# Last history slots weighed by one fused operation each, layer 1's last tile spread over four PSUM banks, its batch moments joined in one aggregation, reciprocal square roots in one step, and the ranks of the batch's own rows kept in PSUM

**Trace summary.** How to read it: one execution, slowest core, us unless ns; L and a number is a source line. 1 busy time by engine, 2 the same in 40 slices (tenths; PEclk the granted TensorE clock), 3 DMA queues, 4 the chain that set the end, 5 groups by cost and what they waited for, 6 DMA issues and landing times.

```text
span 754.6 us, 13818 instructions
## 1 busy us (share of the span) xinstructions
PE 573.8 (76%) x3161; PEld 458.5 (61%) x3161; DVE 511.3 (68%) x1339; ACT 344.0 (46%) x879; POOL 499.6 (66%) x580
## 2 busy tenths in 40 slices
PE   3475677576767676858676886877848989999998
PEld 3462556355546463636454664756627988888888
DVE  8674747484747565655838567575565799998477
ACT  4032344334424252525343443433525778786276
POOL 7677777777777777777777777777774534800055
PEclk9887687868777887867896978968759999999999
DMA  6312111111111111111111111111111000000000
GB/s 206 116 53 53 52 54 52 54 49 53 50 53 53 53 50 53 54 53 50 50 53 53 53 52 54 52 52 53 50 53 36 1 1 2 0 1 1 0 1 1
DMA packets 17229, 34.51 MB, mean 46 GB/s; under 512 B 8104, under 2 KB 8400, under 8 KB 17168
## 3 DMA queue, kind: packets, MB, share of 16 engines
q0 software_dynamic: 14208, 29.13, 13.9%
q1 hardware_dynamic: 2960, 4.67, 1.9%
HBM read 33.76 MB, written 0.01 MB: 45 GB/s over the span
## 4 chain that ended last, share of the span: by engine, by line
DMA 37%; PE 24%; issue 16%; POOL 11%; DVE 7%; ACT 2%; POOLq 1%; ACTq 1%; DVEq 1%
DMA rows<-in_L_rec_user_table_dram,slot_idx 37%; PE ps L1604 13%; POOL rows L525 11%; PE ps L1439 2%; PE ps L1528 2%; PE ps L1619 1%; PE ps L1688 1%; ACT scaled L1253 1%; DVE prod L839 1%; PE ps L1699 1%; DVE stats L1133 1%; DVE work L845 1%; PE ps L1488 1%; PE ps L1681 1%; ACTq L1253 0%
## 5 line engine op out<-in xcount | busy, mean ns | idle before, releaser
L525 POOL DMA_INDIRECT rows<-in_L_rec_user_table_dram,slot_idx x432 | 420.3, 973 | 134.0 <-issue 73.5
L1528 PE MATMUL ps<-scaled,ident 128*128 (+1 forms) x204 | 138.4, 767 | 124.5 <-ACT scaled L1253 124.5
L1253 ACT ACTIVATE scaled<-rows,work (+1 forms) x408 | 130.8, 398 | 137.5 <-DVE work L849 125.2
L839 DVE TENSOR_TENSOR prod<-rows,ps 128x512 f32<-128x512 f32 x122 | 83.5, 684 | 150.5 <-POOLq L532 146.9
L1528 PEld LDWEIGHTS ps<-scaled,ident 128*128 128x128 f32 x204 | 37.0, 227 | 166.5 <-issue 155.9
L1604 PE MATMUL ps<-h,w 128*128 128x256 f32 (+1 forms) x576 | 113.3, 356 | 1.0 <-DVE h L1069 1.0
L1604 PEld LDWEIGHTS ps<-h,w 128*128 128x128 f32 x576 | 99.6, 190 | 12.8 <-issue 1.2
L845 DVE TENSOR_REDUCE work<-prod 128x512 f32 (+1 forms) x122 | 83.7, 686 | 9.7
L1439 PEld LDWEIGHTS ps<-wide,h 128*128 128x128 f32 x512 | 79.1, 240 | 13.5 <-issue 13.5
L1439 PE MATMUL ps<-wide,h 128*128 128x104 f32 x512 | 79.1, 322 | 1.1 <-DVE h L716 1.1
L1499 PEld LDWEIGHTS ps<-both_T,w 128*128 128x128 f32 x512 | 62.0, 192 | 13.9 <-issue 13.9
(11 more groups left out here) (234 smaller groups left out, 925.8 us busy)
## 6 DMA issues: line engine op xcount, KB each, us to landing
rows<-in_L_rec_user_table_dram,slot_idx POOLq DMA_INDIRECT x432, 2.5
w<-in_L_rec_W_dram SPq DMA_DIRECT2D x1, 2048.0 KB, 16.0
w<-in_L_rec_W_dram SPq DMA_DIRECT2D x1, 1536.0 KB, 8.4
h<-in_r_history_users_dram SPq DMA_DIRECT2D x2, 400.0 KB, 3.5
wide<-in_L_rec_user_table_dram,own_idx POOLq DMA_INDIRECT x5, 6.3
wide<-in_L_rec_item_table_dram,own_idx POOLq DMA_INDIRECT x5, 6.5
last_row<-in_L_rec_user_table_dram SPq DMA_DIRECT2D x1, 64.0 KB
last_item<-in_L_rec_item_table_dram SPq DMA_DIRECT2D x1, 64.0 KB
```

The costliest lines, as they stand in the source:

```text
L525: nc.gpsimd.indirect_dma_start(rows[:, s, :], None, user_table, bass.IndirectOffsetOnAxis(slot_idx[:, s:s + 1], 0)).then_inc(landed[s], 16)
L839: nc.vector.tensor_tensor(prod[:, :, :], rows[:, at, :], user_now.unsqueeze(1).to_broadcast([P, GROUP, D]), ALU.mult).then_inc(multiplied, 1)
L1253: sc = nc.scalar.activation(to, rows_flat[:, bass.ds(at + j * D, D)], ACT.Copy, scale=score[:, bass.ds(pair + j, 1)])
L1528: mm = nc.tensor.matmul(ps[:, 1, :], ident[:, :], scaled[:, bass.ds(at, GROUP * D)], start=first, stop=False, skip_group_check=True)
```

**Old kernel.**

| what | value |
|---|---|
| device time, 3 runs | 758.15, 758.2, 753.25 us; median 758.15 |
| profiled execution, its own time | 756.38 us |
| span of its trace | 754.6 us |
| busy: TensorE, VectorE, ScalarE, GpSimd | 76%, 68%, 46%, 66% |
| mean granted TensorE clock | 0.837 of full |
| stream of gathers (first issue to last) | 24.24 to 576.3 us of the trace |
| gathers of the stream | 432; 941 / 947 / 1616 ns (min / median / max) |
| idle time of GpSimd before them | 134.0 us in all |
| one chunk of 256 in the later chunks | 14.7 us from one product to the next |

**Reference program.**

```python
items_emb = item_table[items]                    # (2048, 128)
user_emb = user_table[users]                     # (2048, 128)
hist_emb = user_table[history_users]             # (2048, 100, 128)
scores = jnp.einsum('bhd,bd->bh', hist_emb, user_emb)
user_his_emb = jnp.einsum('bh,bhd->bd', scores, hist_emb)
x = jnp.concatenate([items_emb, user_his_emb, user_emb], axis=1)
x = _dice(_batchnorm(x @ W1 + b1, g1, be1), a1)  # W1 (384, 1024)
x = _dice(_batchnorm(x @ W2 + b2, g2, be2), a2)  # W2 (1024, 512)
return x @ W3 + b3                               # (2048, 1)

def _batchnorm(x, gamma, beta):                  # moments over the batch
    mu, var = x.mean(axis=0, keepdims=True), x.var(axis=0, keepdims=True)
    return (x - mu) / jnp.sqrt(var + 1e-5) * gamma + beta

def _dice(x, alpha):                             # moments over the features
    avg = x.mean(axis=1, keepdims=True)
    var = jnp.sum((x - avg) ** 2 + 0.001, axis=1, keepdims=True)
    ps = jax.nn.sigmoid((x - avg) / jnp.sqrt(var))
    return ps * x + (1.0 - ps) * alpha * x
```

**Modification.** Five things are done. (1) `own_rank` moves from SBUF to PSUM; the two operations that make masks from it read it there. (2) In the last tile the three remaining slots are weighed by one `scalar_tensor_tensor` with accumulation each, behind a single comparison, in place of multiply, reduce and mask for two slots and then one. (3) Layer 1's last tile writes its eight blocks to four banks, two in each, and is handed on by pairs; the fillers write another bank. (4) The moments of the first 14 tiles are written in the form of a partial statistic beside those of the last two, by three small operations in the last tile, and one aggregation for each block joins them all. (5) ScalarE computes `Abs_reciprocal_sqrt` where it computed `Sqrt`, and VectorE's reciprocals are left out; the first use of that table is put ahead of the last slots' scaling.

```diff
-        own_rank = sb("own_rank", [P, 2, TILES])
...
+        own_rank = ps[:, 0, 2 * P + 2 * TILES:2 * P + 4 * TILES].rearrange("p (i s) -> p i s", s=TILES)
...
-        idle_ps = ps[:, 0, 0:P]
+        idle_ps = filler_ps
+        last_l1_ps = [ps[:, (2, 5, 3, 0)[m // 2], (m % 2) * P:(m % 2 + 1) * P] for m in range(M1)]
+
+        def l1_of(t, m):
+            return last_l1_ps[m] if t == TILES - 1 else l1_ps[:, m, :]
...
             def weigh_end(g, t, bound):
 
-                for i, (j, n) in enumerate(END_PARTS):
-                    hold(dve, arrived, g * GROUP + (j + n))
-                    part = bass.ds(g * GROUP + (t * GROUP + j), n)
-                    nc.vector.tensor_tensor(prod[:, j:j + n, :], rows[:, bass.ds((g & (GROUPS - 1)) * GROUP + j, n), :],
-                                            user_now.unsqueeze(1).to_broadcast([P, n, D]), ALU.mult).then_inc(end_multiplied, 1)
-                    dve.wait_ge(end_multiplied, i + 1)
-                    nc.vector.tensor_reduce(raw[:, part], prod[:, j:j + n, :], AX_X, ALU.add).then_inc(end_dotted, 1)
-                    dve.wait_ge(end_dotted, i + 1)
-                    nc.vector.scalar_tensor_tensor(score[:, part], slot_no[:, bass.ds(g * GROUP + j, n)], bound, raw[:, part],
-                                                   ALU.is_lt, ALU.mult).then_inc(end_scored, 1)
+                nc.vector.tensor_scalar(end_live[:, :], slot_no[:, bass.ds(g * GROUP, END_SLOTS)], bound, None,
+                                        ALU.is_lt).then_inc(end_marked, 1)
+                dve.wait_ge(end_marked, 1)
+                for j in range(END_SLOTS):
+                    hold_apart(dve, arrived, g * GROUP + (j + 1))
+                    nc.vector.scalar_tensor_tensor(prod[:, j, :], rows[:, bass.ds((g & (GROUPS - 1)) * GROUP + j, 1), :].squeeze(1),
+                                                   end_live[:, j:j + 1], user_now, ALU.mult, ALU.mult,
+                                                   accum_out=end_score[:, j:j + 1]).then_inc(end_scored, 1)
...
                     layer1_stats(t - 1)
                     dve.wait_ge(stats_done, M1 * t)
 
+                    dve.wait_ge(bn_step[0], M1)
+                    nc.vector.memset(stats1[:, :, t - 2, 3], float((TILES - 2) * P)).then_inc(bn_step[0], 1)
+                    nc.vector.tensor_tensor(stats1[:, :, t - 2, 4], mv[:, :, 0], b1c, ALU.subtract).then_inc(bn_step[0], 1)
+                    nc.vector.tensor_scalar(stats1[:, :, t - 2, 5], mv[:, :, 1], float((TILES - 2) * P), None, ALU.mult).then_inc(bn_step[0], 1)
                     means = stats1[:, :, t - 1, :].rearrange("p m (h s) -> p m h s", s=3)[:, :, :, 1]
                     nc.vector.tensor_tensor(means, means, b1c.unsqueeze(2).to_broadcast([P, M1, 2]), ALU.subtract).then_inc(bn_step[0], 1)
                     with dve.Fori(GROUPS, g1 - g0) as r:
...
             for m in range(M1):
-                if m % 4 == 0:
-                    dve.wait_ge(l1_done, 2 * (TILES - 1) + m // 4 + 1)
-                nc.vector.bn_stats(stats1[:, m, TILES - 1, :], l1_ps[:, m, :]).then_inc(stats_done, 1)
+                if m % 2 == 0:
+                    dve.wait_ge(l1_done, 2 * (TILES - 1) + m // 2 + 1)
+                nc.vector.bn_stats(stats1[:, m, TILES - 1, :], l1_of(TILES - 1, m)).then_inc(stats_done, 1)
+            n = M1 + 4
+            dve.wait_ge(bn_step[0], n)
+            joined = stats1.rearrange("p m t s -> p m (t s)")[:, :, (TILES - 3) * 6 + 3:TILES * 6]
             for m in range(M1):
                 dve.wait_ge(stats_done, M1 * (TILES - 1) + m + 1)
-                nc.vector.bn_aggr(mv_end[:, m, :], stats1[:, m, TILES - 2:TILES, :].rearrange("p t s -> p (t s)")).then_inc(bn_step[0], 1)
-            n = 2 * M1 + 1
-            dve.wait_ge(bn_step[0], n)
-            share = 2.0 / TILES
-            nc.vector.tensor_tensor(mv_end[:, :, 0], mv_end[:, :, 0], b1c, ALU.add).then_inc(bn_step[0], 1)
-
-            nc.vector.scalar_tensor_tensor(bn_v[:, :], mv[:, :, 1], float(TILES - 2) / 2, mv_end[:, :, 1], ALU.mult, ALU.add).then_inc(bn_step[0], 1)
+                nc.vector.bn_aggr(mv_end[:, m, :], joined[:, m, :]).then_inc(aggregated, 1)
+            dve.wait_ge(aggregated, M1)
+            nc.vector.tensor_tensor(bn_m[:, :], mv_end[:, :, 0], b1c, ALU.add).then_inc(bn_step[0], 1)
             dve.wait_ge(bn_step[0], n + 1)
-            nc.vector.tensor_tensor(bn_m[:, :], mv[:, :, 0], mv_end[:, :, 0], ALU.subtract).then_inc(bn_step[0], 1)
-            dve.wait_ge(bn_step[0], n + 3)
-            nc.vector.scalar_tensor_tensor(bn_r[:, :], bn_m[:, :], 1.0 - share, bn_m[:, :], ALU.mult, ALU.mult).then_inc(bn_step[0], 1)
-            nc.vector.scalar_tensor_tensor(bn_m[:, :], bn_m[:, :], 1.0 - share, mv_end[:, :, 0], ALU.mult, ALU.add).then_inc(bn_step[0], 1)
+            nc.vector.tensor_tensor(bn_m[:, :], bn_m[:, :], g1c, ALU.mult).then_inc(bn_step[0], 1)
+            dve.wait_ge(bn_rooted[0], 1)
+            dve.wait_ge(bn_step[0], n + 2)
+            nc.vector.tensor_tensor(bn_m[:, :], bn_m[:, :], bn_r[:, :], ALU.mult).then_inc(bn_step[0], 1)
+            nc.vector.tensor_tensor(scale1[:, :], bn_r[:, :], g1c, ALU.mult).then_inc(bn_step[0], 1)
             dve.wait_ge(bn_step[0], n + 4)
-            nc.vector.tensor_tensor(bn_v[:, :], bn_v[:, :], bn_r[:, :], ALU.add).then_inc(aggregated, 1)
-            dve.wait_ge(bn_rooted[0], 1)
-            nc.vector.reciprocal(bn_r[:, :], bn_s[:, :]).then_inc(bn_step[0], 1)
-            dve.wait_ge(bn_step[0], n + 6)
-            nc.vector.tensor_tensor(scale1[:, :], bn_r[:, :], g1c, ALU.mult).then_inc(bn_step[0], 1)
-            dve.wait_ge(bn_step[0], n + 7)
-            nc.vector.tensor_tensor(bn_m[:, :], bn_m[:, :], scale1[:, :], ALU.mult).then_inc(bn_step[0], 1)
-            dve.wait_ge(bn_step[0], n + 8)
             nc.vector.tensor_tensor(shift1[:, :], be1c, bn_m[:, :], ALU.subtract).then_inc(bn_ready[0], 1)
...
-            def invert(c):
+            def scale(c):
                 w = spans[c][1]
                 dve.wait_ge(rooted, c + 1)
-                nc.vector.reciprocal(inv_ps[c % 2][:, 0:w], root[c % 2][:, 0:w]).then_inc(inverted, 1)
-
-            def scale(c):
-                w = spans[c][1]
-                dve.wait_ge(inverted, c + 1)
 
                 m = M1 if c else M1 // 2
...
-            nc.vector.reciprocal(bn_r[:, 0:M2], bn_s[:, 0:M2]).then_inc(bn_step[1], 1)
+            nc.vector.tensor_tensor(scale2[:, :], bn_r[:, 0:M2], g2c, ALU.mult).then_inc(bn_step[1], 1)
             dve.wait_ge(bn_step[1], M2 + 1)
-            nc.vector.tensor_tensor(scale2[:, :], bn_r[:, 0:M2], g2c, ALU.mult).then_inc(bn_step[1], 1)
+            nc.vector.tensor_tensor(bn_m[:, 0:M2], mv[:, 0:M2, 0], scale2[:, :], ALU.mult).then_inc(bn_step[1], 1)
...
                     dve.wait_ge(rooted2, 1)
-                    nc.vector.reciprocal(inv2[:, first], root2[:, first]).then_inc(inv2_step, 1)
-                    make_args(first, 1)
+                    make_args(first)
...
             def keep_layer1(t, first):
 
-                act.wait_ge(l1_done, 2 * t + first // 4 + 1)
-                if t == TILES - 1:
-                    act.wait_ge(stats_done, M1 * t + first + 4)
+                if t < TILES - 1:
+                    act.wait_ge(l1_done, 2 * t + first // 4 + 1)
                 for m in range(first, first + 4):
-                    nc.scalar.activation(h1[:, m, t * P:(t + 1) * P], l1_ps[:, m, :], ACT.Identity,
+                    if t == TILES - 1 and m % 2 == 0:
+                        act.wait_ge(stats_done, M1 * t + m + 2)
+                    nc.scalar.activation(h1[:, m, t * P:(t + 1) * P], l1_of(t, m), ACT.Identity,
...
+                if t == TILES - 1:
+                    act.wait_ge(dried, 1)
+                    nc.scalar.activation(root_dry[:, :], ones[:, 0:1], ACT.Abs_reciprocal_sqrt)
                 scale_end(g1, t)
...
-            act.wait_ge(dried, 1)
-            nc.scalar.activation(root_dry[:, :], ones[:, 0:1], ACT.Sqrt)
             keep_layer1(TILES - 1, 0)
             keep_layer1(TILES - 1, 4)
 
-            act.wait_ge(aggregated, 1)
+            act.wait_ge(aggregated, M1)
             act.wait_ge(slot_no_made, 4)
-            nc.scalar.activation(bn_s[:, :], bn_v[:, :], ACT.Sqrt, bias=bn_eps[:, 0:1], scale=2.0 / TILES).then_inc(bn_rooted[0], 1)
+            nc.scalar.activation(bn_r[:, :], mv_end[:, :, 1], ACT.Abs_reciprocal_sqrt, bias=bn_eps[:, 0:1]).then_inc(bn_rooted[0], 1)
             act.wait_ge(bn_ready[0], 1)
...
                 if c >= 2:
-                    act.wait_ge(inverted, c - 1)
-                nc.scalar.activation(root[c % 2][:, 0:w], var_ps[:, 0:w], ACT.Sqrt, bias=var_eps[:, 0:1]).then_inc(rooted, 1)
+                    act.wait_ge(arg_ready, c)
+                nc.scalar.activation(inv_ps[c % 2][:, 0:w], var_ps[:, 0:w], ACT.Abs_reciprocal_sqrt,
+                                     bias=var_eps[:, 0:1]).then_inc(rooted, 1)
 
```

(53 more changed lines are left out.)

**After the run.** New time over old: 0.9821, so faster.

| | before | after |
|---|---|---|
| median device time | 756.33 us (753.25 to 758.2, 10 runs) | 742.45 us (741.52 to 746.12, 10 runs) |
| ratio | | 0.9821, 95% interval 0.9801 to 0.9841 |
| profiled execution: span of its trace | 754.6 us | 742.3 us (its own time 744.06 us) |
| busy: TensorE, VectorE, ScalarE, GpSimd | 573.8, 511.3, 344.0, 499.6 us | 568.4, 499.4, 343.1, 486.6 us |
| mean granted TensorE clock | 0.837 | 0.847 |

What follows compares the result with a forecast made beforehand. GpSimd's gather stream was taken to bound over three quarters of the span, then TensorE the chunks. Terms 9 + 1.9 + 0.2 - 0.2, about 11 us from a level of 757; predicted 746.5 us, range 741 to 752.

Steps and rivals of the forecast that it cites:

- The step that sized it: GpSimd's gather stream: mean of 973 ns against 945 is 12 us over 432 gathers; 9 us of it counted.
- the long gathers stand beside masks: Gather stream: all long gathers found stand beside L724 or L729; with ranks in PSUM they should take 0.95 us.
- That discount: Gather stream: GpSimd stands just behind VectorE's next indices in about half the tiles, so stalls become waits; 9 of 12 us.
- Batch norm 1: After layer 1's last tile: joined moments and pairs bring it forward about 1.2 us; fillers hold TensorE until 588.53, nothing arrives.
- The reciprocals: Chunks: 1.76 us reciprocal goes; TensorE gains 1.0 us before the third product, about 0.9 at next variance, nothing later.
- Batch norm 2: Batch norm 2, a term of its own: gives 0.2 us.
- The last slots: Last slots: held by TensorE's release of the buffer and a table load that now stands there; gain nothing.
- The three small operations: The three added operations: cost 0.2 us.
- The rival that was named: Every chunk: new root shares no table with copies and identities; extra 1.28 us loads, about 766 us; slower given 0.03.

**Why the prediction was nearly right, and where its terms were off.**

**The main cause.** The kernel became 13.5 us faster by the ratio (medians 756.33 and 742.45 us), and most of it is one moved table. VectorE's masks for the own user and item rows read two tensors, ranks and column numbers. SBUF and PSUM are the two on-chip memories; the matmuls of these traces write to PSUM. With both tensors in SBUF, a row gather of GpSimd that begins while such an operation runs is held up, and the stream of 432 gathers, one each 1.25 us, has next to no slack to hide it. In the trace of the kernel before 26 gathers are longer than 1.0 us, by 11.8 us together, and each of them ended 0.82 us behind the end of an operation with two SBUF inputs in which it had begun (25 mask operations, and one other on 128x496 values); after, none is longer than 956 ns, and the stream from first to last gather takes 539.99 us instead of 552.07. In a later series, in which the old kernel took 753.92 us, the ranks in PSUM alone gave 744.51 us; all the other parts without it gave 752.81 us, a ratio to the old kernel of 0.9987 (0.9956 to 1.0019). The traces put the one part at 10.0 us (stream of 550.0 us with the ranks back in SBUF, 540.0 with all parts) to 12.5 us (552.1 in the old kernel, 539.6 with this part alone); the second pair holds about 1 us of ordinary gathers, 947 ns in the median in that one trace of the old kernel and 944 in the other six. That it takes two inputs in SBUF is shown from both sides: moving the other input to PSUM instead shortened the stream to 540.1 us, and letting 30 larger masks read SBUF on both sides made 19 gathers longer than 1.0 us and the stream 548.3 us. These last two are one run each, and each shows it gather by gather.

The Trainium skill says so too: "GPSIMD Engine Reference", section "Specifications", has GpSimd's SBUF interfaces shared with VectorE, and contention with VectorE instructions that have two SBUF inputs. The masks agree with it; the sizes are these runs': up to 0.67 us for a gather beside an operation of 0.82 us, up to 1.05 beside one of 1.22. The operation that weighs the scores, on only 128x4 values and with both tensors in SBUF, does not show it: in the kernel after ten gathers began with 0.19 us or more of it still to run, and all ten took 0.94 to 0.95 us.

**The step that sized it.** The prediction took 12 us from the mean length of the gathers (973 against 945 ns) and gave 3 of it back, because in about half the tiles GpSimd stands just behind VectorE's next indices. That discount was wrong. The gathers took 12.7 us less, and their waits grew by 1.6 us in all, 1.0 of it before the first one, so 0.6 us was lost in the stream and not 3. That the long gathers stand beside masks was right, but for one of the 26, which was held by another operation with two SBUF inputs. What the discount missed, an inference from the waits, is that VectorE's place in a tile is itself set by the rows that arrive: with the stream earlier, VectorE is earlier as well. It waited for arrived rows ahead of its products for 132.9 us after and 146.9 before, and GpSimd for indices of a running tile 4.2 us (10 times), before 3.7 (8 times).

**Batch norm 1.** The prediction said that pairs of banks and joined moments bring it forward by about 1.2 us and that nothing arrives, since 20 filler matmuls hold TensorE. Right, and the size too: the first normalisation is 12.53 us earlier while the pooled rows are 11.19 us earlier, a gain of 1.34 us; the first average is 11.18 us earlier. With 14 fillers the stretch from the pooled product to the first subtraction fell from 8.34 to 7.22 us.

**The reciprocals.** They were to give 1.9 us at two waits of TensorE, ahead of the third product and of the next variance, and nothing later. The first wait (1.02 us) is gone; the second fell from 0.91 to 0.60 us only. From the first average to the fourth chunk's variance the traces differ by 1.52 us, so the term was 0.4 too large; the size is not chance, as this stretch took 33.74 or 33.75 us in all three traces with VectorE's reciprocals and 32.22 in all three without them and with 20 fillers. In the later chunks it is 14.7 us per chunk in both, bound by TensorE: there 1.76 us less on VectorE is worth nothing. Batch norm 2 was to give 0.2 us and gave 0.28, with the whole rest of the chunks.

**The last slots and the added operations.** Nothing was expected from the fused weighing, because TensorE's release of a buffer and a table load hold ScalarE there. Right: VectorE had its last score 2.98 us behind the start of the last gather and not 3.84, but ScalarE began to weigh rows with the scores 3.80 us behind it in both. The three small operations were to lose 0.2 us. They lost nothing: VectorE's product behind them began 0.08 us later against the gather beside it, and the pooled rows came 5.36 us behind the last gather, before 5.37.

**What the sum did not have.** Two stages became longer. Up to the first gather it is 0.90 us more, which is not the change's: other kernels of this study show either value, 24.2 or 25 us, with the ranks in PSUM or in SBUF. It goes with TensorE's granted clock, which rose to its upper level at 13.8 us in the trace before and at 20.2 us in the one after (the last section has the numbers). And the end is 0.68 us longer: the bias of the first gates, an operation of VectorE on 128x8 values with both inputs in SBUF, took 1.19 us instead of 0.28 while GpSimd worked on tiles of 128x512. It waited for GpSimd, the same contention the other way round: in all seven traces this operation ended 0.01 or 0.02 us behind the end of one of GpSimd's, which take 0.77 us each, and in the kernel after it began 0.34 us into one and ended with the next, at 723.10 us. In the three other kernels with the same code it took 0.46, 0.47 and 1.19 us, so this loss, too, depends on how the two engines happen to meet. No run took GpSimd's operations away. The profiled execution of the kernel after was 1.6 us slower than the median of the ten; these two delays would add up to it, which is not shown.

**The rival that was named.** A reciprocal root in a table of its own would have added table loads of 1.28 us in every chunk. (The 766 us for this does not follow from one load in each of nine chunks, which is 11.5 us, about 758 us in all.) ScalarE loads tables 21 times before and 21 times after: the new function stands where the square root stood, and copies, identities and squares need no load beside it. By the Trainium skill, "ScalarE activation tables: per-element evaluation and per-set limits", section "What a function is on this engine", functions in one set need no switch and a switch costs 1283 ns; the trace's loads are 1283 ns each, and the page's rule holds here.

Summed from the rows: 12.1 for the stream, 1.5 for the chunks, 0.3 behind them, less 0.9 at the start and 0.7 at the end, 12.3 us. The forecast had 9, 1.9, 0.2, and 0.2 lost, 10.9 us, which from its level of 757 is 746.1 and not the 746.5 stated: the direction and the main term came from the profile, the stream was 3 us too small.

**What to carry to other kernels.**

When GpSimd issues the stream that bounds a kernel, look for single instructions of it that are longer than the median, and for the VectorE instruction that runs beside them; an operation with two SBUF inputs and many values is the suspect, and here putting either input into PSUM removed the stall, with the operation still at 0.81 or 0.82 us. A stage that is bound by a stream has little slack: a stall of 0.45 us on average in 26 of 432 gathers was worth more than all the operations saved elsewhere. Before shortening a chain, ask what holds the next engine anyway; here fillers did for batch norm 1, and a full TensorE did for the reciprocals.

**What was not expected of the hardware.**

- The stall depends on which of the two comes first. A gather that starts while a mask operation with two SBUF inputs runs ends 0.81 to 0.82 us after it (operation ends at 158.87 and 187.36, gathers at 159.68 and 188.18); an operation that starts 0.10 us into a gather leaves it at 0.94 us.
- Four of the 30 larger masks show the other order. There a gather began 0.01 to 0.03 us behind the operation and still took 0.94 us, and the operation took 1.26 to 1.29 us in place of 1.21 to 1.23. But in the kernel before a gather that began 0.02 us behind a mask was the longest of all, 1.62 us, so the starts in the rows do not tell which of the two is held when they begin together.
- TensorE's granted clock does not rise at the same moment in every execution. From 10.62 us on TensorE runs filler matmuls in all seven traces. In the kernel before they take 421 ns each up to 13.8 us and 275 ns from there on; that is the moment at which the trace's records of the granted clock begin, with 1.00. In the kernel after both stand at 20.2 us. Later in both traces matmuls of this form take 421 ns where the record says 0.50, the lower of the two levels (1.2 GHz), and 275 ns where it says 1.00 (2.4 GHz). So the same 16 fillers took 2.05 us before and 3.78 us after, at different clocks, and the first gather came 0.90 us later. A view of either stretch gives a clock of 1.00, as the stretch without a record counts as full. The clock rose between 13.7 and 15.5 us in four of the traces and between 19.8 and 20.2 in three (the kernel after, the one with the column numbers in PSUM and the one with larger masks in SBUF); what set the moment is open.

```profile
15.86 2.05 PE L1418 MATMUL ps<-not_before,ident 128*128 128x128 f32 x16 [0.88 <-DVE bin_ends L699]
```

```profile
16.23 3.78 PE L1402 MATMUL ps<-not_before,ident 128*128 128x128 f32 x16 [0.31 <-DVE bin_ends L699]
```
